# Two expert mixtures whose gate exponential moves from ScalarE to GpSimd as a power of e

## The chip, the cores and the metric

The kernel runs on the 8 cores of one Trainium2 chip. Every core computes two of the sixteen sequences (512 tokens of width 128), with its own copy of the weights, and the cores do not talk to each other. The metric is the time on the device, in microseconds (us), of the slowest core. A core has TensorE (PE, matrix products into the PSUM banks; its weight loads are listed as PEld), VectorE (DVE), ScalarE (ACT), GpSimd (POOL) and SyncE (SP, which issues most DMAs). Each engine works through its own list of instructions in order, and semaphores tie the lists together.

## The reference, cut to what matters

Eight layers follow one another: attention, mixture, attention, mixture, selective scan, mixture, window attention, FP4 MLP, each as `x = layernorm(x + layer(x))`. The change concerns the first mixture (layer 2) and the third (layer 6). Both route every token to 2 of 8 experts:

```
first:  logits = gelu(x @ wg1 + bg1) @ wg2           # [tokens, 8]
        p      = softmax(logits)                     # over all 8
        gates  = p at the two largest logits, 0 elsewhere
        y      = sum_r gates_r * gelu(x @ w_in[r]) @ w_out[r]
third:  logits = x @ gate_w.T                        # [tokens, 8]
        gates  = exp of the two largest logits, divided by their own sum, 0 elsewhere
        y      = shared expert(x) + sum_r gates_r * silu(x @ w1[r].T) @ w2[r].T
```

In both the exponential is taken of the logits less their maximum in the token. The kernel runs every expert on every token and multiplies by the gate, which is zero for most.

## The kernel before, in words

`Program.build` runs the layers as stages, one block of the five engine lists each, with a meeting of all engines between two blocks. The tags are a0 (head attention), f0 (first mixture), a1, f1 (second mixture), m2 (selective scan), f2 (third mixture), a3, f3. A stage also carries the weight loads and weight splits of the stages after it (`ahead`).

`mixture` writes f0, f1 and f2. Tokens lie along the 512 columns of a bank, the hidden width along the 128 partitions. A unit k is 128 hidden rows of one expert: f0 has 8 experts of 2 units (16), f2 has 9 experts of 4 units (36). TensorE makes unit k from three products of 128x512 (`hidden`, lines 947 to 963: high and low parts of weight and input), and takes it outward three units later with three more (`outward`, line 995). Between them ScalarE applies the activation in the bank (line 907), a high part `hh` is rounded by VectorE (line 1169) or, in some units, by ScalarE (line 918), and VectorE takes the low part `hl` as the difference (line 1178). Four banks hold hidden units, so `hidden(k)` waits for `hl` of unit k - 4, and `outward(k)` waits for `hl` of unit k.

The gates are made beside the first units. TensorE makes the logits (in f0 behind a hidden layer of 32 rows that ScalarE passes through Gelu, line 888). VectorE copies them, subtracts the maximum into `ta` (line 1091), marks the largest (`choose_first`, lines 1100 to 1103), and the second largest (`choose_second`, lines 1109 to 1112, which overwrites `ta`). ScalarE takes the exponential of `ta` into `te` (`score`, line 892): in f0 behind the activation of unit 0, in f2 ahead of it. VectorE multiplies, sums, divides and writes `G` (`set_gates`, lines 1115 to 1120), in f0 behind `hl` of unit 1, in f2 behind `hl` of unit 0. TensorE turns `G` (`gates_turned`, line 978, with six filler products in front of it, in unit 5 of f0 and unit 4 of f2), ScalarE copies the result, VectorE subtracts the low part (`low_gates`, line 1125), and from then on TensorE spreads one expert's gate over the partitions at a time (`gate`, line 993). All of these sit at fixed places of the engines' lists: an engine that waits for the gates holds up everything behind it on its own list.

GpSimd's list in a mixture has the low parts of the later experts' weights (`low`, line 861, each waiting for ScalarE's `split`, line 884), the sums of gated outputs (line 871), and at the end of a stage the reciprocal root of the variance as a power (`Tail.pool`, line 124, of 2 or 4 columns). SP issues the remaining experts' weights at the start of the stage.

ScalarE holds one table of functions at a time. A load (ACT_TABLE_LOAD) is put by the compiler in front of the first activation whose function the table at hand lacks; Copy and Identity need none. In f0 the order Gelu, Exp, Gelu makes three loads. In f2 the first Exp finds the table that the scan left behind, and the Silu behind it has a load.

Of the kernel before, what the change touches and what calls it, by code (L numbers as in the profile page):

```python
# [12 lines left out]
ALU = mybir.AluOpType  # L13
ACT = mybir.ActivationFunctionType
AX = mybir.AxisListType

P = 128
# [4 lines left out]
KC = T // P  # L22
NTILE = NTOK // P
LN_EPS = 1e-5
NI = 352
WIDE = (NI + P - 1) // P * P

# [159 lines left out]
class Program:  # L187
# [154 lines left out]
    def head_attention(self, sb):  # L342
# [50 lines left out]
        def main(load):  # L393
# [15 lines left out]
            score = [bA[0][:, H * H:], bC[0][:, H * H:], bA[1][:, H * H:], bB[0][:, 0:H * H]]  # L409
# [45 lines left out]
            def scalar(act, ahead):  # L455
                load.scalar(act)
                act.wait_ge(vec_loaded, 16)
                for s in range(S):
                    act.wait_ge(lat_ps[s], 1)
                    act.activation(lat_h[s][:], bB[s][0:DL, 0:T], ACT.Identity, bias=vec[0:DL, 2:3]).then_inc(lat_half[s], 1)  # L460
                for s in range(S):
                    for t in range(KC):
                        n = s * KC + t
                        act.wait_ge(tok_ps, n + 1)
                        if n == BY_POOL:
                            act.activation(qtok[:].rearrange("p h d -> p (h d)"), tok[n][:, 0:D], ACT.Copy)
                        act.activation(key_view(n), tok[n][:, D:2 * D].rearrange("p (g d) -> p g d", g=H),
                                       ACT.Copy).then_inc(tok_kept, 1)
                for s in range(S):
                    act.wait_ge(v_ps[s], 1)  # L470
                    act.activation(qkv[s][:, 2, :], bB[s][:, T:2 * T], ACT.Identity, bias=vec[:, 5:6]).then_inc(v_done[s], 1)
                ahead(act, slice(0, 1))
                for n in SHIFTED:
                    act.wait_ge(shifted, at(SHIFTED, n))
                    act.activation(pe_[:, n, :, :], s_[:, n, :, :], ACT.Exp, scale=SCALE).then_inc(exp_done, 1)
                    if n == SHIFTED[1]:
                        ahead(act, slice(1, None))
                for s in range(S):
                    act.wait_ge(ont_ps[s], 1)
                    act.activation(ot[s][:], bB[s][:, 0:T], ACT.Copy).then_inc(ont_kept[s], 1)  # L480
                for s in range(S):
                    tail[s].act(act)
# [217 lines left out]
    def mixture(self, sb, router, act_fn, n_shared, ht, rms=False, biases=False, latent=False,  # L700
# [6 lines left out]
        NR = 8  # L707
# [16 lines left out]
        def sem(name):  # L724
            return self.semaphore(f"{tag}_{name}")
# [62 lines left out]
                                                    (setup_scalar, idle, idle)))  # L788

        def main():  # L790
            V, ta, te, tb_, s1, s2 = (sb(n, [P, NTILE, NR]) for n in ("V", "ta", "te", "tb", "s1", "s2"))
            m1, m2 = sb("m1", [P, NTILE]), sb("m2", [P, NTILE])
            gst = sb("gst", [2 * GK, NB], F32R)
            hh, hl = sb("hh", [P, HR, NB], F32R), sb("hl", [P, HR, NB], F32R)
            gsb, tmp, acc = sb("gsb", [P, GB, NB]), sb("tmp", [P, 2, NB]), sb("acc", [P, NB])
# [7 lines left out]
            if latent:  # L803
# [9 lines left out]
            h_ps, h_act, h_high, h_high_act, h_split, o_ps, o_read = (sem("hidden_ready"), sem("hidden_activated"),  # L813
                                                          sem("hidden_high"), sem("hidden_high_by_scalar"),
                                                          sem("hidden_split"), sem("out_step"), sem("out_gated"))
            acc_done, last_gated = sem("acc_done"), sem("last_expert_gated")
            if rms:
                rh_done, rl_done = sem("rms_high"), sem("rms_low")

# [36 lines left out]
                ahead(sp, slice(1))  # L856

            def gpsimd(pool, ahead):
                def low(e):
                    pool.wait_ge(w_high, e - EARLY + 1)  # L860
                    pool.tensor_tensor(w_l[:, e % WR, :], w_in[:, e % RAW, :], w_h[:, e % WR, :].bitcast(F32),  # L861
                                       ALU.subtract).then_inc(w_low, 1)

                for e in range(NE):
                    if e + EARLY < NE:
                        low(e + EARLY)
                    r = e - n_shared
                    if acc_count(r) > 1 and 0 <= r < NR - 1:
                        pool.wait_ge(o_read, r + 1)
                        pool.wait_ge(acc_done, acc_count(r) - 1)  # L870
                        pool.tensor_tensor(acc[:], acc[:], tmp[:, r % 2, :], ALU.add).then_inc(acc_done, 1)  # L871
                    for k in range(e * ht, (e + 1) * ht):
                        ahead(pool, pieces(k))
                ahead(pool, slice(1))
                for s in range(S):
                    tail[s].pool(pool)

            def scalar(act, ahead):
# [10 lines left out]

                def score():  # L890
                    act.wait_ge(shifted, 1)
                    act.activation(te[:], ta[:], ACT.Sigmoid if router == "sigmoid" else ACT.Exp).then_inc(exp_done, 1)

                def rms_high(g):
                    if g:
# [2 lines left out]

                if rms:
                    rms_high(0)  # L900
                if router != "mlp":
                    score()
                for k in range(NU):
                    e, j = divmod(k, ht)
                    act.wait_ge(h_ps, k + 1)
                    hidden = ps[bH[k % HP]][:]
                    act.activation(hidden, hidden, act_fn, bias=b1[:, k:k + 1] if biases else 0.0).then_inc(h_act, 1)  # L907
                    if k == 0 and router == "mlp":
                        score()
                    if rms and k == 3:  # L910
                        rms_high(1)
                    if small and j == ht - 1 and e + EARLY < NE:
                        split(e + EARLY)
                    if rounded_by_scalar(k):
                        act.wait_ge(h_act, k + 1)
                        if k >= HR:
                            act.wait_ge(o_ps, k - HR + 1)
                        act.activation(hh[:, k % HR, :], hidden, ACT.Copy).then_inc(h_high_act, 1)  # L918
                    if k == GT:
                        act.wait_ge(gt_ps, 1)  # L920
                        act.activation(gst[:], ps[bR][0:2 * GK, :], ACT.Copy).then_inc(gt_high, 1)
                    for r in range(NR):
                        if gate_at(r) == k:
                            act.wait_ge(gbc_ps, r + 1)
                            if r >= GB:
                                act.wait_ge(o_read, r - GB + 1)
                            act.activation(gsb[:, r % GB, :], ps[bG][:], ACT.Copy).then_inc(gbc_kept, 1)
                    if j == ht - 1 and e + EARLY < NE and not small:
                        split(e + EARLY)
                    ahead(act, pieces(k))  # L930
                    if n_shared and k == n_shared * ht + LAG - 1:
                        if biases:
                            act.wait_ge(bias_ps, 1)
                        else:
                            act.wait_ge(o_ps, n_shared * ht)
                        act.activation(acc[:], ps[bO[0]][:], ACT.Copy).then_inc(acc_done, 1)
# [131 lines left out]
            def vector(dve, ahead):  # L1068
# [34 lines left out]
                    link(v.tensor_tensor(s1[:], tb_[:], wide(m2), ALU.is_equal))  # L1103

                def choose_second():
                    if router != "sigmoid":
                        dve.wait_ge(exp_done, 1)
                    vals = te if router == "sigmoid" else V
                    link(v.scalar_tensor_tensor(ta[:].rearrange("p t r -> p (t r)"), s1[:].rearrange("p t r -> p (t r)"), -3e38,
                                                vals[:].rearrange("p t r -> p (t r)"), ALU.mult, ALU.add))  # L1110
                    choose(ta, s2)
                    link(v.tensor_tensor(s1[:], s1[:], s2[:], ALU.add))

                def set_gates():
                    link(v.tensor_tensor(ta[:], te[:], s1[:], ALU.mult))
                    link(v.tensor_reduce(m1[:], (ta if router == "logits" else te)[:], AX.X, ALU.add))
                    link(v.reciprocal(m2[:], m1[:]))
                    link(v.tensor_tensor(ta[:], ta[:], wide(m2), ALU.mult))
                    for u in range(2):
                        m = v.tensor_copy(G[:, :, u, n_shared:NE], ta[:])  # L1120
                    m.then_inc(g_done, 1)
# [603 lines left out]
    def selective_scan(self, sb):  # L1725
# [9 lines left out]
        def sem(name):  # L1735
            return self.semaphore("m2_" + name)
# [30 lines left out]
        def main():  # L1767
# [41 lines left out]
            def scalar(act, ahead):  # L1809
# [28 lines left out]
                for q in range(NQ):  # L1838
# [7 lines left out]
                    if k == 0:  # L1846
                        act.wait_ge(c_ps, n + 1)
                        if n >= 2:
                            act.wait_ge(hc_done, 2 * n - 2)
                        act.activation(cs[:, n % 2, :], ps[bC[n % 2]][:], ACT.Copy).then_inc(c_kept, 1)  # L1850
                for s in range(S):
                    tail[s].act(act)

# [607 lines left out]
```

## Time and profile before

| what | value |
|---|---|
| runs | 483.16, 483.71, 502.96 us; median 483.71 us |
| the profiled execution | span 480.7 us on the slowest core (core 1), 475.9 us on the quickest |
| its own time | only the span is recorded; the median of the runs stands 3.0 us above it |
| busy share of the span | PE 90%, DVE 80%, ACT 49%, POOL 42% |
| the first mixture on core 1 | from about 48.6 to 91.2 us |
| the third mixture on core 1 | from about 361.3 to 428.2 us |

The span runs from the first to the last instruction of the slowest core. The shares are averages over eight stages that differ, so they say little of one stage; the start of the two mixtures is read from timelines. In a timeline a row is one instruction or a run of equal ones: start in the span, duration, engine, line, what it writes and reads. A bracket at the end is the engine's idle time just before it and what ended that.

### The profile page before, as it was taken

The page shows a single profiled execution, that of the slowest core. Times are in us where ns is not written, and L with a number is a line of the kernel's source. Part 1 is how long each engine was busy: PE and PEld are TensorE (multiplying, and loading weights), DVE is VectorE, ACT ScalarE, POOL GpSimd, SP SyncE. Part 2 cuts the span into 40 slices and gives each one's busy share as a digit, 9 for nine tenths or more (in the row PEclk, how much of TensorE's full clock was granted, in tenths as well). Part 3 has the DMA queues.
Part 4 walks back from the last instruction along what each step waited for, and adds up shares of the span by engine and source line. Part 5 has one row for each costly group of instructions (what it writes and reads, how often), then busy time and mean ns, then how long its engine had stood idle before and what let it go on. Part 6 is the DMA issues. An engine that isn't in the chain of part 4 may idle for free. (4 is left out here: it accounts for less than half of the span.)

```text
span 480.7 us, 6909 instructions; the slowest of 8 cores (475.9 to 480.7 us)
## 1 busy us (share of the span) xinstructions
PE 434.6 (90%) x2358; PEld 319.9 (67%) x2358; DVE 384.9 (80%) x761; ACT 234.1 (49%) x411; POOL 201.9 (42%) x188
## 2 busy tenths in 40 slices
PE   8989899879999998999999975988878999988894
PEld 6877556768898998877777742322246777766663
DVE  5987587759888855498888689999977988858895
ACT  3350964144444435277766286555515777523120
POOL 2883244245445422423664341777731455332101
PEclk9998999989999999989999995699999999999899
DMA  6830300320000000026230060000002230000000
GB/s 144 261 111 2 88 0 1 109 79 1 0 1 1 3 1 23 9 95 164 87 98 1 0 155 0 1 0 0 1 0 94 83 117 0 0 2 0 2 1 22
DMA packets 10875, 21.15 MB, mean 44 GB/s; under 512 B 3060, under 2 KB 5720, under 8 KB 10776
## 3 DMA queue, kind: packets, MB, share of 16 engines
q1 hardware_dynamic: 10376, 18.72, 13.0%
q0 software_dynamic: 320, 1.84, 1.7%
q8 instruction: 19, 0.31, 0.2%
q14 instruction: 16, 0.13, 0.1%
q10 hardware_dynamic: 144, 0.15, 0.1%
HBM read 20.44 MB, written 0.26 MB: 43 GB/s over the span
## 5 line engine op out<-in xcount | busy, mean ns | idle before, releaser
L1178 DVE TENSOR_TENSOR f_hl<-bank,f_hh 128x512 fp32r<-128x512 f32 x92 | 63.1, 689 | 3.9 <-ACT f_hh L918 1.5
L861 POOL TENSOR_TENSOR f_w_l<-f_w_in,f_w_h 128x1024 fp32r<-128x1024 f32 (+1 forms) x19 | 41.0, 2160 | 48.1 <-ACT f_w_h L884 48.1
L1169 DVE CAST f_hh<-bank 128x512 fp32r<-128x512 f32 x66 | 45.5, 689 | 10.1 <-ACT bank L907 8.7
L284 PE MATMUL bank<-still 128*128 128x256 bf16 x394 | 51.4, 284 | 1.4 <-POOL still L324 1.1
L1805 POOL TENSOR_TENSOR m_hc<-m_h,m_cs 128x512 f32<-128x512 f32 x31 | 39.4, 1270 | 24.3 <-DVE m_h L1974 24.3
L871 POOL TENSOR_TENSOR f_acc<-f_acc,f_tmp 128x512 f32<-128x512 f32 x20 | 25.8, 1290 | 50.4 <-DVE f_tmp L1140 50.4
L284 PEld LDWEIGHTS bank<-still 128*128 128x128 bf16 x394 | 39.4, 102 | 10.3 <-issue 3.1
L1896 PE MATMUL bank<-m_hc,idF 128*128 128x512 f32 x64 | 38.3, 697 | 8.6 <-POOL m_hc L1805 8.6
L1380 POOL TENSOR_TENSOR a_up_in<-a_up_in 128x256 f32<-128x256 f32 x32 | 23.9, 760 | 49.3 <-DVE a_up_in L1643 49.2
L62 PE MATMUL bank<-f_hh,f_w_h 128*128 128x512 f32 x92 | 40.7, 442 | 3.3 <-DVE f_hl L1178 3.3
L907 ACT ACTIVATE bank<-bank 128x512 f32<-128x512 f32 x52 | 30.1, 584 | 22.5 <-PE bank L963 22.5
L1974 DVE TENSOR_TENSOR_SCAN m_h<-bank,m_dbu 128x512 f32<-128x512 f32 x32 | 38.7, 1212 | 0.0
L64 PE MATMUL bank<-f_hl,f_w_h 128*128 128x512 f32 x92 | 36.4, 395 | 0.0
L63 PE MATMUL bank<-f_hh,f_w_l 128*128 128x512 f32 x92 | 36.2, 393 | 0.0
L1844 ACT ACTIVATE bank<-m_delta,m_a 128x510 f32<-128x510 f32 x32 | 22.1, 690 | 26.2 <-DVE m_h L1974 24.0
L907 ACT ACTIVATE bank<-bank,f_b 128x512 f32<-128x512 f32 x40 | 26.4, 661 | 15.6 <-PE bank L963 15.1
L1402 ACT ACTIVATE a_pt<-bank 128x512 f32<-128x512 f32 x32 | 18.7, 594 | 25.7 <-PE bank L1524 25.7
L1539 PE MATMUL bank<-a_va,a_pt 128*128 128x65 f32 x256 | 31.0, 275 | 0.0
L1539 PEld LDWEIGHTS bank<-a_va,a_pt 128*128 128x128 f32 x256 | 29.8, 192 | 0.9
L1896 PEld LDWEIGHTS bank<-m_hc,idF 128*128 128x128 f32 x64 | 10.8, 204 | 28.7 <-POOL m_hc L1805 25.1
L1654 DVE TENSOR_REDUCE a_negm<-bank 128x2 f32<-128x512 f32 x32 | 22.0, 689 | 6.4 <-PE bank L1498 5.9
L62 PEld LDWEIGHTS bank<-f_hh,f_w_h 128*128 128x128 f32 x92 | 17.4, 189 | 13.4 <-DVE f_hl L1178 5.5
(377 smaller groups left out, 1107.2 us busy)
## 6 DMA issues: line engine op xcount, KB each, us to landing
f_w_in<-in_f_w SPq DMA_DIRECT2D x19, 512.0 KB, 5.2
a_up_in<-in_a_up SPq DMA_DIRECT2D x5, 512.0 KB, 7.3
f_w_in<-in_f_w SPq DMA_DIRECT2D x8, 256.0 KB, 5.2
m_sel<-in_m_sel POOLq DMA_DIRECT2D x1, 1024.0 KB, 10.5
f_sel<-in_f_sel POOLq DMA_DIRECT2D x3, 256.0 KB, 8.5
a_fw_in<-in_f_w SPq DMA_DIRECT2D x1, 576.0 KB, 4.1
a_cs<-in_a_cs SPq DMA_DIRECT2D x2, 256.0 KB, 6.7
a_wout<-in_a_wout SPq DMA_DIRECT2D x1, 512.0 KB, 9.0
```

The source lines that it names most:

```text
L62: nc.tensor.matmul(out, wh, xh, start=start, stop=False)
L63: nc.tensor.matmul(out, wl, xh, start=False, stop=False)
L64: return nc.tensor.matmul(out, wh, xl, start=False, stop=stop)
L284: self.nc.tensor.matmul(bank[:, 0:T], self.still[:, 0:P], self.still[:], start=True, stop=True)
L861: pool.tensor_tensor(w_l[:, e % WR, :], w_in[:, e % RAW, :], w_h[:, e % WR, :].bitcast(F32), ALU.subtract).then_inc(w_low, 1)
L907: act.activation(hidden, hidden, act_fn, bias=b1[:, k:k + 1] if biases else 0.0).then_inc(h_act, 1)
L1169: v.tensor_copy(hh[:, k % HR, :], hidden).then_inc(h_high, 1)
L1178: v.tensor_tensor(hl[:, k % HR, :], hidden, hh[:, k % HR, :].bitcast(F32), ALU.subtract).then_inc(h_split, 1)
L1539: m = nc.tensor.matmul(out, pt[:, n % NP, k * T + t * P:k * T + (t + 1) * P], va[:, k, h, :], start=(k == 0), stop=(k == KC - 1))
L1805: pool.tensor_tensor(hc[:, q % RC, :], h[:, q % RH, :], cs[:, n % 2, :], ALU.mult).then_inc(hc_done, 1)
L1896: nc.tensor.matmul(ps[bY[k]][:], self.idF[:], hc[:, q % RC, :], start=False, stop=(n == NST - 1)).then_inc(sum_done, 1)
L1974: v.tensor_tensor_scan(h[:, q % RH, :], dA[q % RA], dbu[:, q % RD, :], 0.0, ALU.mult, ALU.add).then_inc(h_done, 1)
```

## The change

The exponential of the first and the third mixture is taken by GpSimd, as e to the power of `ta`, with a tile that holds e in every element. ScalarE's `score` stays for the second mixture (Sigmoid) alone. `choose_second` writes to a new tile `left` instead of over `ta`, and its wait for the exponential moves to the head of `set_gates`. At the end of a0 ScalarE gets one Gelu of one column, and at the end of m2 one Silu of one column, both into a tile that nobody reads.

```
+E = 2.718281828459045
...
# head attention (a0), scalar, behind the softmax exponentials
+                act.activation(self.act_pad[:], self.mhalf[:, 0:1], ACT.Gelu)
...
# mixture
-            V, ta, te, tb_, s1, s2 = (sb(n, [P, NTILE, NR]) for n in ("V", "ta", "te", "tb", "s1", "s2"))
+            V, ta, te, tb_, left, s1, s2 = (sb(n, [P, NTILE, NR]) for n in ("V", "ta", "te", "tb", "left", "s1", "s2"))
+            if router != "sigmoid":
+                euler = sb("euler", [P, NTILE * NR])
...
             def gpsimd(pool, ahead):
+                if router != "sigmoid":
+                    pool.memset(euler[:], E).then_inc(base_set, 1)
+                    pool.wait_ge(base_set, 1)
+                    pool.wait_ge(shifted, 1)
+                    pool.tensor_tensor(te[:].rearrange("p t r -> p (t r)"), euler[:], ta[:].rearrange("p t r -> p (t r)"),
+                                       ALU.pow).then_inc(exp_done, 1)
...
-                    act.activation(te[:], ta[:], ACT.Sigmoid if router == "sigmoid" else ACT.Exp).then_inc(exp_done, 1)
+                    act.activation(te[:], ta[:], ACT.Sigmoid).then_inc(exp_done, 1)
...
-                if router != "mlp":
+                if router == "sigmoid":
                     score()
...
-                    if k == 0 and router == "mlp":
-                        score()
...
                 def choose_second():
+                    vals = te if router == "sigmoid" else V
+                    link(v.scalar_tensor_tensor(left[:].rearrange("p t r -> p (t r)"), s1[:].rearrange("p t r -> p (t r)"), -3e38,
+                                                vals[:].rearrange("p t r -> p (t r)"), ALU.mult, ALU.add))
+                    choose(left, s2)
+                    link(v.tensor_tensor(s1[:], s1[:], s2[:], ALU.add))
+
+                def set_gates():
                     if router != "sigmoid":
                         dve.wait_ge(exp_done, 1)
-                    vals = te if router == "sigmoid" else V
-                    link(v.scalar_tensor_tensor(ta[:].rearrange("p t r -> p (t r)"), s1[:].rearrange("p t r -> p (t r)"), -3e38,
-                                                vals[:].rearrange("p t r -> p (t r)"), ALU.mult, ALU.add))
-                    choose(ta, s2)
-                    link(v.tensor_tensor(s1[:], s1[:], s2[:], ALU.add))
-
-                def set_gates():
                     link(v.tensor_tensor(ta[:], te[:], s1[:], ALU.mult))
...
# selective scan (m2), scalar, behind the last decay
+                act.activation(self.act_pad[:], self.mhalf[:, 0:1], ACT.Silu)
```

## Rows read from the trace of the kernel before

**Rows 1.** Busy time in two stretches: us, then PE, PEld, DVE, ACT, POOL, clock.

```profile
46.00:88.00 42.00, 38.55 (x185) 26.91 (x184) 29.86 (x75) 24.43 (x42) 15.05 (x13) 1.00 0.09 26
361.00:432.00 71.00, 67.46 (x316) 51.30 (x314) 57.53 (x114) 42.35 (x73) 29.89 (x23) 1.00 0.15 50
```

**Rows 2.** Timeline of ScalarE, start of f0.

```profile
48.85 1.28 ACT L888 ACT_TABLE_LOAD   x1 [0.82 <-PEq L258]
50.15 0.68 ACT L888 ACTIVATE f_hid_r<-bank,f_bg 32x512 f32<-32x512 f32 x1
...
53.38 1.28 ACT L907 ACT_TABLE_LOAD   x1
...
55.69 0.59 ACT L918 ACTIVATE f_hh<-bank 128x512 fp32r<-128x512 f32 x1
```

**Rows 3.** Timeline of VectorE, start of f0.

```profile
52.42 0.19 DVE L1091 TENSOR_TENSOR f_ta<-f_V,f_m 128x32 f32<-128x32 f32 x1
...
56.98 0.19 DVE L1115 TENSOR_TENSOR f_ta<-f_te,f_s 128x32 f32<-128x32 f32 x1
...
58.94 0.69 DVE L1178 TENSOR_TENSOR f_hl<-bank,f_hh 128x512 fp32r<-128x512 f32 x1 [0.21 <-ACT f_hh L918]
...
60.98 0.68 DVE L1125 TENSOR_TENSOR f_gst<-bank,f_gst 32x512 fp32r<-32x512 f32 x1
```

**Rows 4.** Timeline of TensorE, start of f0.

```profile
49.35 0.39 PE L64 MATMUL bank<-XL,f_wrh 128*32 128x512 f32 x1
...
57.12 0.50 PE L62 MATMUL bank<-f_hh,f_w_h 128*128 128x512 f32 x1 [1.25 <-DVE f_hl L1178]
...
61.72 0.50 PE L993 MATMUL bank<-f_gst,f_sel 64*128 64x512 f32 x1 [0.43 <-DVE f_gst L1125]
```

**Rows 5.** GpSimd by line and shape: count, busy us, mean ns, idle before.

```profile
L871 POOL TENSOR_TENSOR f_acc<-f_acc,f_tmp 128x512 f32<-128x512 f32 x20 | 25.8, 1290 | 50.4 <-DVE f_tmp L1140 50.4
...
L124 POOL TENSOR_TENSOR f_rstd<-f_var,mhalf 128x2 f32<-128x2 f32 x6 | 4.2, 700 | 30.6 <-DVE f_var L304 30.5
...
L124 POOL TENSOR_TENSOR f_rstd<-f_var,mhalf 128x4 f32<-128x4 f32 x2 | 2.0, 1012 | 2.4 <-DVE f_var L98 2.4
```

**Rows 6.** Timelines of VectorE and GpSimd: a hand-over in the tail of m2.

```profile
357.28 0.17 DVE L304 TENSOR_SCALAR m_var<-m_meanvar 128x2 f32<-128x2 f32 x1
...
357.53 0.71 POOL L124 TENSOR_TENSOR m_rstd<-m_var,mhalf 128x2 f32<-128x2 f32 x1 [5.34 <-DVE m_var L304]
```

**Rows 7.** Timeline of ScalarE, start of f2.

```profile
363.98 1.28 ACT L907 ACT_TABLE_LOAD   x1
```

**Rows 8.** Timeline of VectorE, start of f2.

```profile
363.50 0.19 DVE L1091 TENSOR_TENSOR f_ta<-f_V,f_m 128x32 f32<-128x32 f32 x1
...
365.98 0.69 DVE L1169 CAST f_hh<-bank 128x512 fp32r<-128x512 f32 x1
...
367.31 0.18 DVE L1115 TENSOR_TENSOR f_ta<-f_te,f_s 128x32 f32<-128x32 f32 x1
...
369.09 1.29 DVE L1178 TENSOR_TENSOR f_hl<-bank,f_hh 128x512 fp32r<-128x512 f32 x2
```

**Rows 9.** Timeline of TensorE, start of f2.

```profile
367.45 0.50 PE L62 MATMUL bank<-f_hh,f_w_h 128*128 128x512 f32 x1 [1.53 <-DVE f_hl L1178]
...
369.98 0.48 PE L62 MATMUL bank<-f_hh,f_w_h 128*128 128x512 f32 x1
```

**Rows 10.** Timeline of ScalarE, end of a0.

```profile
33.50 0.38 ACT L480 ACTIVATE a_ot<-bank 128x256 f32<-128x256 f32 x1 [2.12 <-PE bank L563]
```

**Rows 11.** Tile f_w_in, first issue of f0 (48.85): us from issue to landing.

```profile
DMA to landing us min/median/max: 2.6/2.6/2.6
```

**Rows 12.** Windows of 2 us, PE alone: us, PE busy, clock, DMA share, GB/s.

```profile
104.00:106.00 2.00, 1.22 (x4) 0.60 0.00 0
106.00:108.00 2.00, 2.00 (x9) 0.55 0.00 0
...
366.00:368.00 2.00, 0.55 (x2) 1.00 0.11 45
```

More of the change, by code:

```diff
@@ L815, in main @@
                                                           sem("hidden_split"), sem("out_step"), sem("out_gated"))
-            acc_done, last_gated = sem("acc_done"), sem("last_expert_gated")
+            acc_done, last_gated, base_set = sem("acc_done"), sem("last_expert_gated"), sem("base_set")
             if rms:
```

## The prediction, made blind

> **What bounds the kernel now.** The windows by stage come first: TensorE is busy 38.55 of 42 us in the stretch of the first mixture and 67.46 of 71 us in that of the third [rows 1]. Once a mixture runs, TensorE sets its pace, and only its gaps can be won or lost. The timelines of the two starts show those gaps. In f0 TensorE stands 1.25 us before the outward products of unit 1 and 0.43 us before the first gate product, each time for VectorE [rows 4]. In f2 it stands 1.53 us, again for VectorE [rows 9]. So VectorE's list, in which the gates are made, sets the start of both stages, and I follow that list.
>
> **The pow.** This is the term that decides. GpSimd takes powers today at the end of the stages: 0.70 us for 2 columns, 1.01 us for 4 [rows 5]. That is 0.156 us for each further column, and 0.39 us that no column adds. The new one has 32: 0.39 + 32 x 0.156 = 5.4 us; the slowest pairing of single rows gives some 5.7. I take 5.5, an estimate from these rows by a straight line over eight times their width. From below, GpSimd's addition of 512 columns takes 1.29 us, at most 0.0025 us a column [rows 5]; at that price the 28 columns beyond the 4 add 0.07 us and the pow costs 1.1. From above, nothing in the trace excludes twice the line, 11 us, since the exponent now differs in every element. The row nearest to a pow of 32 columns is the pow of 4, so I stay with the line.
>
> By the Trainium skill (GPSIMD Engine Reference, section Performance versus the Vector engine) an elementwise instruction of two inputs on GpSimd takes about 2.6 cycles an element at 1.2 GHz; by that, as an estimate, 32 columns would cost 0.07 us beside the dispatch, and both waits below would vanish. The two pow rows contradict it for this operation, by some seventy times a column.
>
> **First mixture.** TensorE's last product of the router's hidden layer ends at 49.35 + 0.39 = 49.74 [rows 4]. ScalarE starts on it at 50.15, behind a table load that runs from 48.85 for 1.28 us [rows 2]. With the table already there it starts at about 49.77: 0.38 us won, and the logits and `ta` with it. `ta` is ready at 52.42 + 0.19 = 52.61 [rows 3], then at 52.23. A hand-over from VectorE to GpSimd takes 357.53 - (357.28 + 0.17) = 0.08 us [rows 6]; I take the same back. The pow runs from 52.31 to 57.81, and VectorE has it at 57.89.
>
> What would VectorE reach without that wait? The Exp, its load and the load back to Gelu (1.28 us at 53.38) leave ScalarE's list, whose rounding of unit 1 now starts at 55.69 [rows 2]; it would come some 2 us earlier, by about 53.6. VectorE then goes by its own work: ten small instructions at 0.22 (0.19 and the gap behind, [rows 3]), `hl` of unit 0 at 0.69 and of unit 1 at 0.6, from 52.23 on: set_gates could start at 55.7 against 56.98 [rows 3], 1.3 us earlier. It starts at 57.89 instead, 0.9 us later than before. Behind it wait, on VectorE, `hl` of units 2 and 3, rounding and `hl` of unit 4, and the low gates: 60.98 - 56.98 = 4.00 us, of which the 0.21 us of idle at 58.94 go, as ScalarE is early now: 57.89 + 3.79 = 61.68 against 60.98. The gate product at 61.72, which waits for the low gates, moves by **+0.7 us**, and everything behind it, since TensorE runs without a gap from there. Without the wait it would move by -1.3 - 0.2 = -1.5.
>
> **Third mixture.** The Silu load at 363.98 [rows 7] ends at 365.26; unit 0's activation behind it ends just before VectorE's cast at 365.98, which comes at the end of VectorE's own choosing [rows 8]. So its removal wins about nothing: VectorE is no earlier. `ta` is ready at 363.50 + 0.19 = 363.69; the pow runs from 363.77 to 369.27 and VectorE has it at 369.35. set_gates started at 367.31 [rows 8]: 2.0 us later. From there to the end of the next `hl` is 369.09 + 0.69 - 367.31 = 2.47 us, so TensorE's outward product of unit 1 comes at 369.35 + 2.47 + 0.05 = 371.87 against 369.98 [rows 9]: **+1.9 us**, with no later gap to take it back (3.5 us of gaps in 71, of which 1.53 lie ahead of the wait [rows 1, 9]).
>
> **Costed at nothing.** The Gelu at the end of a0 (1.28 and some 0.2 us) lies in ScalarE's idle 2.12 us before 33.50 [rows 10]; in a core where that gap were short it would cost the difference on the tail, at most 1.5. The Silu at the end of m2 has the whole tail of the scan. The memset of e runs before the logits. On GpSimd's list the low parts of the weights wait behind the pow; their first readers are units 8, well after. SP waits in f2 for these low parts before it issues weights that are rounded two experts later, so a delay under 1 us there is covered. ScalarE's weight split in f0 moves to about 53; its weights land at 48.85 + 2.6 = 51.45 [rows 11], else it would hold ScalarE back. The moved wait in choose_second was no wait before.
>
> **Sum.** 0.7 + 1.9 = +2.6 us: a span of 483.3 for 480.7. The median of the runs stands 3.0 above the span of the profiled execution, and 483.7 + 2.6 = **486.3 us**. With a pow of d us the sum is -1.5 + (d - 3.4) + (d - 3.6), each bracket counted only where positive: even at about 4.2 us.
>
> **Rivals.**
> *The pow is hidden* (ends faster): a pow of 32 columns costs hardly more than one of 4, its price being start-up. It decides below 4.2 us; at 1.1 neither VectorE waits, f0 gains 1.5, f2 nothing: 482.2 us. Against it: doubling the columns added 0.31 us to 0.70. For it: only two widths, both tiny. Chance 0.12. The Trainium skill's cycle count (GPSIMD Engine Reference, same section) would put the kernel here.
> *The pow is dearer*: 8 us and more, as the exponents are general. At 11 us, -1.5 + 7.6 + 7.4 = +13.5: 497.2 us. For it: the traced powers all have the exponent -0.5. Against: nothing measured. Chance 0.08, of which 0.04 beyond 9.1 us.
> *The clock drops as well*: TensorE gets new standstills of about 1 and 1.1 us in f0 and 0.9 and 0.7 us in f2. In a1, after such short ones, the granted clock was 0.60 and 0.55 over 4 us, the lower of its levels for most of it; yet after 1.45 idle us of 366 to 368 it was 1.00 [rows 12]. One drop costs 4 x 0.43 = 1.7 us where TensorE is the bound: 488.0, with two 489.7. Chance 0.25.
> *The table is not kept over the stage border*: the load returns to the start of f0, and `ta` with its pow is 0.38 us later: 486.7. Against: the first Exp of f2 has no load in front of it, the table came from the scan. Chance 0.05.
> My forecast as it stands: 0.50, by itself 484.5 to 488, for a pow of 4.6 to 6.4 us.
>
> **Range and chances.** From 482.0, which takes in the hidden pow, to 490.0, which takes in the dropped clock and a pow up to 7.4 us; outside lie the dearest pow and the scatter of a run. Two per cent is 9.7 us, about what a measurement of this kernel can tell from no change. Slower than 493.4 needs a pow over 9.1 us or one of 8 with a clock drop: 0.05. Faster than 474.0 none of the cases reaches: 0.01. Within: 0.94.
>
> **What would show it.** One GpSimd power of 32 columns in each of f0 and f2, 5 to 6 us long; VectorE idle before line set_gates starts with, released by GpSimd, about 2.2 us in f0 and 2.0 in f2; ScalarE without a table load in f0 and at the start of f2, one more at the end of a0 and m2; the hidden layer's Gelu 0.4 us earlier against its product; f0 0.7 and f2 1.9 us longer, other stages alike. A pow below 4.2 us, or VectorE without idle there, makes the forecast wrong; so does a gap further on that takes the delay back.

## The result, and the profile after

The changed kernel takes **493.13 us** (median of 4 runs, 491.45 to 493.78) against 483.44 us for the kernel before beside it: a ratio of **1.0203, 95% interval 1.0179 to 1.0227**, slower by 9.7 us where 2.6 were predicted and where the range ended at 490.0. The profiled execution has spans of 486.0 to 489.7 us by core, the longest again on core 1. That is 9.0 us over the span of before on the same core; the mean over the eight cores grew from 478.44 to 488.11, by 9.67. Some executions of a kernel find the cores of one die at a lower clock and take some per cent longer: the medians and the ranges in brackets are of all runs, while the ratios leave such executions out.

The first reading is by stage. Fixed instructions on TensorE mark the borders: the head of a mixture runs from its first router product to its first gate product. Means over the eight cores, in us:

| kernel | f0 head | f0 rest | a1 | f1 | m2 | f2 head | f2 rest | a3 and f3 |
|---|---|---|---|---|---|---|---|---|
| before | 12.83 | 29.81 | 109.72 | 73.10 | 84.65 | 12.81 | 54.17 | 51.95 |
| after | 15.06 | 30.13 | 110.33 | 74.32 | 84.58 | 18.36 | 54.16 | 52.53 |
| difference | +2.23 | +0.32 | +0.61 | +1.23 | -0.07 | +5.55 | -0.01 | +0.58 |

So three places grew that the prediction has to answer for: the start of f0 (+0.7 predicted), the start of f2 (+1.9 predicted), and f1, which the change was not thought to touch. (Two cores of before lose 0.85 us of f1 to a stretch of lower clock; the other six take 72.88 us.)

GpSimd's timeline, core 1 of the changed kernel (columns as in [rows 2]), shows the pow of either mixture and the instruction behind it:

```profile
52.46 5.43 POOL L867 TENSOR_TENSOR f_te<-f_euler,f_ta 128x32 f32<-128x32 f32 x1 [2.68 <-DVE f_ta L1100]
57.85 2.48 POOL L872 TENSOR_TENSOR f_w_l<-f_w_in,f_w_h 128x512 fp32r<-128x512 f32 x2
...
366.70 5.43 POOL L867 TENSOR_TENSOR f_te<-f_euler,f_ta 128x32 f32<-128x32 f32 x1 [1.32 <-DVE f_ta L1100]
372.09 2.33 POOL L872 TENSOR_TENSOR f_w_l<-f_w_in,f_w_h 128x1024 fp32r<-128x1024 f32 x1
```

The pow takes 5.43 us; the line through [rows 5] gave 5.4. At once behind it runs the split of the weights (`low`), which had come due during the pow and stood behind it on the list. In f0 these are two splits in 2.48 us; in the kernel before they began apart, with 1.37 us of rest between them:

```profile
55.87 1.26 POOL L861 TENSOR_TENSOR f_w_l<-f_w_in,f_w_h 128x512 fp32r<-128x512 f32 x1 [9.51 <-ACT f_w_h L884]
58.50 1.28 POOL L861 TENSOR_TENSOR f_w_l<-f_w_in,f_w_h 128x512 fp32r<-128x512 f32 x1 [1.37 <-ACT f_w_h L884]
```

VectorE's timeline on the same core answers [rows 3] and [rows 8]:

```profile
54.06 0.19 DVE L1087 TENSOR_TENSOR f_tb<-f_left,f_m 128x32 f32<-128x32 f32 x1
...
57.92 1.24 DVE L1124 TENSOR_TENSOR f_ta<-f_te,f_s 128x32 f32<-128x32 f32 x1 [2.04 <-POOL f_te L867]
59.20 0.19 DVE L1125 TENSOR_REDUCE f_m<-f_te 128x4 f32<-128x32 f32 x1
59.42 0.18 DVE L1126 RECIPROCAL f_m<-f_m 128x4 f32<-128x4 f32 x1
59.63 0.75 DVE L1127 TENSOR_TENSOR f_ta<-f_ta,f_m 128x32 f32<-128x32 f32 x1
...
372.16 2.32 DVE L1124 TENSOR_TENSOR f_ta<-f_te,f_s 128x32 f32<-128x32 f32 x1 [1.92 <-POOL f_te L867]
374.51 0.19 DVE L1125 TENSOR_REDUCE f_m<-f_ta 128x4 f32<-128x32 f32 x1
374.73 0.18 DVE L1126 RECIPROCAL f_m<-f_m 128x4 f32<-128x4 f32 x1
374.94 0.19 DVE L1127 TENSOR_TENSOR f_ta<-f_ta,f_m 128x32 f32<-128x32 f32 x1
```

The waits for GpSimd are the predicted ones, 2.04 and 1.92 us, and in f0 they end at 57.92, where 57.89 was predicted. What is new stands in the second column. The two products of the gates, both with two inputs in SBUF, take 1.24 and 0.75 us in f0 and 2.32 and 0.19 us in f2, where [rows 3] and [rows 8] have 0.19 and 0.18. The long ones lie inside the splits and end with one: 57.85 + 2.48 = 60.33 holds both products of f0, 372.09 + 2.33 = 374.42 the first of f2 (it ends at 374.48). The reduction and the reciprocal, with one input each, ran beside the same splits at their usual time.

TensorE's timeline, core 1, against [rows 4] and [rows 9]:

```profile
60.74 0.63 PE L991 MATMUL bank<-idF,f_G 128*64 128x128 f32 x4 [2.47 <-DVE f_G L1129]
...
63.97 0.50 PE L1002 MATMUL bank<-f_gst,f_sel 64*128 64x512 f32 x1 [0.97 <-DVE f_gst L1134]
...
375.49 0.63 PE L991 MATMUL bank<-idF,f_G 128*64 128x128 f32 x4 [2.86 <-DVE f_G L1129]
376.81 0.50 PE L63 MATMUL bank<-f_hh,f_w_h 128*128 128x512 f32 x1 [0.69 <-DVE f_hl L1187]
...
377.94 0.63 PE L968 MATMUL bank<-XH,f_w_h 128*128 128x512 f32 x1
...
382.74 0.49 PE L1002 MATMUL bank<-f_gst,f_sel 64*128 64x512 f32 x1
```

TensorE stands 2.47 us before the turning of the gates in f0 and 2.86 us in f2. Behind the second standstill a product of 128x512 takes 0.63 where others in the stage take 0.39. The windows say why: TensorE's granted clock (the figure behind the five busy times) is at its lower level, 1.2 GHz or 0.50 of full speed, until about 380.5.

```profile
376.00:378.00 2.00, 1.31 (x6) 0.96 (x5) 1.93 (x5) 0.59 (x1) 0.00 (x0) 0.80 0.50 195
378.00:380.00 2.00, 2.00 (x6) 1.61 (x5) 1.97 (x3) 0.54 (x1) 0.00 (x0) 0.50 0.00 0
380.00:382.00 2.00, 2.00 (x9) 1.57 (x8) 1.90 (x3) 0.59 (x2) 0.00 (x0) 0.85 0.00 0
```

All eight cores show such a stretch at this place; in the kernel before the clock there is 1.00 throughout.

ScalarE's timeline, core 1, shows the preload where the change put it, at the end of a0, and against [rows 2] and [rows 7] starts of f0 and f2 without a table load:

```profile
31.46 1.28 ACT L479 ACT_TABLE_LOAD   x1
32.75 0.20 ACT L479 ACTIVATE act_pad<-mhalf 128x1 f32<-128x1 f32 x1
33.57 0.38 ACT L482 ACTIVATE a_ot<-bank 128x256 f32<-128x256 f32 x1 [0.61 <-PE bank L565]
...
49.85 0.68 ACT L899 ACTIVATE f_hid_r<-bank,f_bg 32x512 f32<-32x512 f32 x1 [1.75 <-PE bank L65]
...
366.70 1.98 ACT L918 ACTIVATE bank<-bank 128x512 f32<-128x512 f32 x3 [3.06 <-PE bank L972]
```

The preload still ends in idle time, 0.61 us of it left over from the 2.12 of [rows 10]. The other one, of Silu, runs in the tail of m2, at 352.73.

Last, f1. A whole expert of four units lies between two gate products. TensorE's gate products in the middle of f1, core 1, first before and then after:

```profile
229.61 0.50 PE L993 MATMUL bank<-f_gst,f_sel 64*128 64x512 f32 x1
...
235.67 0.50 PE L993 MATMUL bank<-f_gst,f_sel 64*128 64x512 f32 x1
```

```profile
232.14 0.50 PE L1002 MATMUL bank<-f_gst,f_sel 64*128 64x512 f32 x1
...
238.33 0.50 PE L1002 MATMUL bank<-f_gst,f_sel 64*128 64x512 f32 x1
```

6.06 us became 6.19, with no idle time and the clock at 1.00. The instructions of f1 are the same; what differs is that `left`, a tile of 128 bytes in each partition, is declared in f1 as well. By the addresses of the compiled programs f1's moving tiles (the operands that TensorE streams past the weights) lie 128 bytes lower than before, while its weights stay. In f0 and f2 the change adds two such tiles, `left` and `euler`, together 256 bytes, and there the pace behind the first gate product stayed (29.82 us on the cores without a low clock, 54.16).

### The profile page after: what moved, and what is told of

It reads as the page before. It is cut to its first block and busy times, and to the rows that moved or that the text cites. A ratio compares the mean times of both kernels' runs of the same rounds, so it can differ in the third digit from the quotient of the medians.

```text
span 489.7 us, 6912 instructions; the slowest of 8 cores (486.0 to 489.7 us)
## 1 busy us (share of the span) xinstructions
PE 435.4 (89%) x2358; PEld 318.5 (65%) x2358; DVE 387.7 (79%) x761; ACT 232.3 (47%) x409; POOL 213.5 (44%) x192
```

## The experiments

The theory had four parts: **(1)** the wait for the pow, as predicted; **(2)** the splits that start when the pow ends and hold VectorE's products of two SBUF inputs; **(3)** the lower clock behind the longer standstill of f2; **(4)** the new place of f1's tiles. The rival to 2 and 3 was a dearer wait for the pow with everything else following from it; the rival to 4 was some other effect of the changed program.

### The splits wait until the gates are done

```
                                        ALU.pow).then_inc(exp_done, 1)
+                    pool.wait_ge(g_done, 1)
```

> GpSimd waits for the gates (g_done) after its power, so that its weight split (low) no longer starts beside set_gates. Theory A (the split holds up VectorE's products of two SBUF operands: in the changed kernel they took 1.24 and 0.75 us in f0 and 2.32 us in f2 where 0.19 is usual): these products go back to 0.19, the head of f0 (first router product to first gate product) falls from 15.0 to about 13.4 us, that of f2 from 17.8-19.2 by 2.1 us, and by some 1.5 more if the shorter standstill spares the clock; median about 489.4 us, 487.9 with the clock spared. Theory B (a product is slow because it reads what GpSimd has just written): the first product of set_gates stays at 1.2 and 2.3 us, median 493 us.

Measured: 485.58 us (485.14 to 486.36), ratio 1.0061 (1.0044 to 1.0077). The head of f0 is 13.41 us on every core (15.02 on the cores of after without a low clock), that of f2 14.67 on most. VectorE's first gate product is back to its usual time, though it still waits as long for the pow:

```profile
58.72 0.19 DVE L1125 TENSOR_TENSOR f_ta<-f_te,f_s 128x32 f32<-128x32 f32 x1 [2.05 <-POOL f_te L867]
...
369.79 0.19 DVE L1125 TENSOR_TENSOR f_ta<-f_te,f_s 128x32 f32<-128x32 f32 x1 [1.92 <-POOL f_te L867]
```

One waiting instruction gives back about 7 of the 9.7 us (the ratio falls from 1.0203 to 1.0061, and 1.42% of 483 is 6.9). The median is 2.3 us below the 487.9 expected with the clock spared: beside the two heads, a1 came out 0.96 us shorter on the mean of the cores, f0 behind its head 0.33 and f1 0.29, and these were not expected. In f0 the wait gives back 15.02 - 13.41 = 1.61 us, exactly what the two products had over their usual time, 1.05 + 0.56. The low clock in f2 went with it: the windows of all eight cores have 1.00 from 366 to 384 us. Part 2 is shown; that a product is slow because it reads what GpSimd has just written is excluded, as it still reads that and takes 0.19 us.

### A cheap operation in place of the pow

```
-                                       ALU.pow).then_inc(exp_done, 1)
+                                       ALU.add).then_inc(exp_done, 1)
```

(on top of the run above)

> As e1, with an addition in the place of the power (the gates are then other numbers; nothing else is left out): GpSimd's instruction costs about 0.3 us for 5.4. Theory A: VectorE waits for it nowhere; the head of f0 is about 11.3 us (12.83 before, less the 1.5 that ScalarE's loads cost), that of f2 12.8 as before; f1 stays slow at 74.3; median about 483.4 us. The wait for the power is then e1 less e2, 2.2 us in f0 and 1.9 in f2. Rival (what ScalarE gave up was hidden anyway): head of f0 12.8, median 485 us.

Measured: 482.76 us (482.02 to 491.19), ratio 1.0009 (0.9993 to 1.0024). GpSimd's row, core 1:

```profile
52.30 0.25 POOL L867 TENSOR_TENSOR f_te<-f_euler,f_ta 128x32 f32<-128x32 f32 x1 [2.68 <-DVE f_ta L1101]
```

The heads are 11.27 and 12.79 us. So the pow's wait costs 13.41 - 11.27 = 2.14 us in f0 and 14.67 - 12.79 = 1.88 in f2; predicted were 0.7 + 1.5 = 2.2 and 1.9. The gain from the table loads, without the wait, is 12.83 - 11.27 = 1.56 in f0, predicted 1.5, and none in f2. Part 1 and the gains stand as predicted. Of the 1.56 us that f0 gained, f1 takes back 0.97 on the mean of the cores; the 0.6 us that are left do not stand out of the interval.

### More filler products ahead of the gates in f2

```
-                self.keep_running(ps[bR if router == "mlp" else bG], 6)
+                self.keep_running(ps[bR if router == "mlp" else bG], 6 if router == "mlp" else 30)
```

(the changed kernel otherwise)

> The changed kernel, with 30 filler products for 6 ahead of the turning of the gates in f2, so that TensorE works through the 2.9 us in which it waits for the gates. Theory A (this standstill drops the granted clock to 0.5 for about 3.4 us right behind it, on every core): no low clock behind 372 us, the head of f2 16.3 us for 17.8 to 19.2, median about 491.3 us. Rival (the low clock comes from elsewhere, as from the tail of the scan): low clock and head of f2 as in the changed kernel, median 493.1 us.

Measured: 491.54, 491.64, 499.1 and 499.34 us. No ratio is on record for it, so it is read from its stages. TensorE's timeline and one window, core 1:

```profile
370.39 3.45 PE L285 MATMUL bank<-still 128*128 128x256 bf16 x30
374.08 0.63 PE L991 MATMUL bank<-idF,f_G 128*64 128x128 f32 x4 [0.24 <-DVE f_G L1129]
...
379.78 0.50 PE L1002 MATMUL bank<-f_gst,f_sel 64*128 64x512 f32 x1
```

```profile
376.00:378.00 2.00, 2.00 (x10) 1.63 (x9) 1.93 (x4) 0.58 (x1) 0.00 (x0) 1.00 0.00 0
```

The fillers run through the standstill, the clock stays at 1.00 (2.4 GHz) on every core, and the way from the turning of the gates to the first gate product takes 379.78 - 374.08 = 5.70 us where core 1 of after needs 382.74 - 375.49 = 7.25. The head of f2 is 16.80 us on seven cores: that is 14.67 + 2.13, the splits' cost alone (2.32 against 0.19 for the product). The changed kernel has 17.75 to 19.23, so the lower clock costs 1.0 to 2.4 us by core. Part 3 is shown, and the expected 16.3 was half a microsecond low: without the fillers VectorE's stall is all of the rest.

### The second mixture without the extra tile

```
-            V, ta, te, tb_, left, s1, s2 = (sb(n, [P, NTILE, NR]) for n in ("V", "ta", "te", "tb", "left", "s1", "s2"))
+            V, ta, te, tb_, s1, s2 = (sb(n, [P, NTILE, NR]) for n in ("V", "ta", "te", "tb", "s1", "s2"))
+            left = ta if router == "sigmoid" else sb("left", [P, NTILE, NR])
```

(the changed kernel otherwise)

> The changed kernel, but f1 has no tile left and reuses ta as before, so that its tiles behind it lie 128 bytes off and where they lay before. Theory A (the place of the moving operands sets the pace of f1's products, 0.227 us each before, 0.232 after): f1 falls from 74.3 to 72.9 us on all cores, other stages unchanged, median about 491.7 us. Rival (f1's pace came from the state of the chip in those runs): f1 74.3, median 493.1 us.

Measured: 491.42 us (490.9 to 492.67), ratio 1.0184 (1.0163 to 1.0204). f1 takes 73.18 us on every core against 74.32; an expert takes 6.07 us again. Behind a0 the other stages kept their lengths within 0.2 us on the mean, but for f2's head with its low clock (17.98 against 18.36). The 0.3 us to 72.88 are spent at the end of f1, where TensorE waits 0.60 us for its own sequencer before the first product of m2; the kernel before and every run with the waiting splits have 0.31 there. It is 0.60 in the three kernels whose splits run right behind the pow (this one, the changed kernel and the one with more fillers). What sets that wait stays open.

### The kernel before with an unused tile in f1, 128 and 256 bytes

```
+            if router == "sigmoid":
+                shift = sb("shift", [P, 32])      # 128 bytes; [P, 64] for 256
```

> The kernel before with one unused tile of 128 bytes a partition in the second mixture, so that the tiles behind it move by 128 bytes; no instruction differs. If the place of the moving tiles against the weights sets the pace of the products, four units of the second mixture take 6.20 us in place of 6.07, the stage 74.0 to 74.3 us in place of 72.9, and the kernel before grows by 1.0 to 1.3 us. Rival: the slower pace came from something else in the changed kernel (its other instructions, or the clock), and then the stage stays at 72.9 us and the time at that of before.

> The kernel before with one unused tile of 256 bytes in the second mixture, twice that of the run that made the stage 74.0 us. If the place within 256 bytes sets the pace, the stage is back at 72.9 us and the time at that of before. Rival: any shift from the old place costs, or the cost grows with it; then 74.0 us or more, and the kernel before plus 1 us.

Measured: with 128 bytes 484.04 us (483.32 to 485.58), ratio 1.0017 (1.0005 to 1.0029), with 256 bytes 483.17 us, ratio 1.0007 (0.9991 to 1.0023). f1 takes 74.01 us with the first and 72.88 with the second, on the mean of the cores. TensorE's gate products, core 1, with 128 bytes and with 256:

```profile
228.43 0.50 PE L995 MATMUL bank<-f_gst,f_sel 64*128 64x512 f32 x1
234.62 0.50 PE L995 MATMUL bank<-f_gst,f_sel 64*128 64x512 f32 x1
```

```profile
228.97 0.50 PE L995 MATMUL bank<-f_gst,f_sel 64*128 64x512 f32 x1
235.04 0.50 PE L995 MATMUL bank<-f_gst,f_sel 64*128 64x512 f32 x1
```

6.19 and 6.07 us for the same instructions. A tile that nobody touches slows the stage by 1.1 us, and twice that tile does not: part 4 is shown. Three places were tried: 0 and 256 bytes are quick, 128 is slow.

### The same idea used on f2

```
+            if router == "logits":
+                shift = sb("shift", [P, 48])      # 192 bytes, in the kernel before
```

> The kernel before with one unused tile of 192 bytes a partition in the third mixture, so that the hidden tiles hh and hl lie at the same place within 256 bytes as the weights; no instruction differs. If equal places make a product of 128x512 take 0.227 in place of 0.2325 us, the 108 outward products gain 0.6 us: the third mixture behind the first gate product takes 53.6 in place of 54.15 us, and the time falls by 0.6 us. Rival: only the products whose moving tile and weights both changed in the second mixture (the inward ones too) show it, or it is not the equality that counts; then 54.15 us and no change.

Measured: 482.86 us (481.3 to 521.63), ratio 0.9987 (0.9974 to 1.0000). f2 behind its first gate product takes 54.01 us on every core instead of 54.17: 0.16 us, a quarter of what was expected. That the ratio comes to the expected 0.6 us is chance: no other stage was touched. That equal places of weights and moving tiles give the quick pace is thereby not borne out; the place counts, but which rule it follows stays open.

### Both mendings together

```
+            left = ta if router == "sigmoid" else sb("left", [P, NTILE, NR])
...
+                    pool.wait_ge(g_done, 1)
```

> The changed kernel with both mendings: GpSimd's first weight split waits until the gates are done, and the second mixture reuses its old tile, so that its tiles lie where they lay before. If the split's stall and the placement are separate and complete causes of what the wait for the power does not explain, the time is the 485.6 us of the run with the wait on the split less the 1.2 us that the placement was worth, 484.4 us, and 1.7 us above the kernel before; the first gate product comes 13.4 us after the first router product in the first mixture and 14.7 us in the third, and a unit group of four takes 6.07 us in the second mixture. Rival: the extra tile is not the cause in the second mixture when the rest is mended, and the time stays at 485.6 us.

Measured: 484.22 us (483.71 to 518.8), ratio 1.0025 (1.0011 to 1.0039). The heads are 13.41 and 14.67, f1 72.89 us on every core: all parts but the pow's wait are gone. By core means the span is 480.91, 2.47 above before, beside 0.58 + 1.86 in the two heads and the prediction's own +2.6. That the whole span agrees so closely is partly luck: a1 is 0.5 us shorter than before and the last stages 0.5 us longer. The slowest core grew less, 1.2 us by the ratio: in a1 a core takes about 109.0 or about 110.4 us from run to run, in this kernel's profile 109.0 on seven cores, in that of before on four, and that moves the slowest core by as much as the effect.

### Another way round the table loads

After Gelu, Tanh may need no load of its own (the run below decides), and e^x is (1 + t)/(1 - t) with t = tanh(x/2). In the kernel before, with the Gelu preload at the end of a0:

```
+                    if router == "mlp":
+                        act.activation(te[:], ta[:], ACT.Tanh, scale=0.5).then_inc(exp_done, 1)
+                        return
...
                 def set_gates():
+                    if router == "mlp":
+                        link(v.tensor_scalar(tb_[:], te[:], -1.0, 1.0, ALU.mult, ALU.add))
+                        link(v.reciprocal(tb_[:], tb_[:]))
+                        link(v.scalar_tensor_tensor(te[:].rearrange("p t r -> p (t r)"), te[:].rearrange("p t r -> p (t r)"), 1.0,
+                                                    tb_[:].rearrange("p t r -> p (t r)"), ALU.add, ALU.mult))
```

> The kernel before with another way round the table loads of the first mixture: ScalarE keeps the scoring but takes Tanh of half the shifted logit, with Gelu's table loaded at the end of the stage in front, and VectorE makes the exponential as (1+t)/(1-t) with three small operations ahead of the gates; second and third mixtures are untouched. If the table loads are on the path of the first mixture, as the run with the cheap operation in place of the power says (1.56 us without the wait), the gain is that less three operations of 0.19 us and their links, about 0.6 to 0.8 us: the first gate product comes 12.0 to 12.3 us after the first router product in place of 12.83, and the time is 0.6 to 0.8 us under the kernel before. Rival: Tanh has a table of its own; then two loads of 1.28 us stand where they stood, and the time is that of before plus 0.6 us.

Measured: 484.19 us (483.12 to 518.96), ratio 1.0016 (1.0000 to 1.0031). There is no table load at the start of f0, so the rival falls, and yet the head is 14.26 us: 1.4 longer than before, where 0.6 to 0.8 less was expected. GpSimd's and VectorE's timelines, core 1:

```profile
54.01 1.29 POOL L862 TENSOR_TENSOR f_w_l<-f_w_in,f_w_h 128x512 fp32r<-128x512 f32 x1 [7.76 <-ACT f_w_h L885]
56.65 1.29 POOL L862 TENSOR_TENSOR f_w_l<-f_w_in,f_w_h 128x512 fp32r<-128x512 f32 x1 [1.34 <-ACT f_w_h L885]
```

```profile
54.05 1.30 DVE L1082 TENSOR_TENSOR f_tb<-f_ta,f_m 128x32 f32<-128x32 f32 x1
...
56.90 1.07 DVE L1120 TENSOR_SCALAR f_tb<-f_te 128x32 f32<-128x32 f32 x1
```

The same collision, without any pow. ScalarE is quicker, so the splits start earlier, at 54.01 in place of 55.87, and meet VectorE's choosing. The second operation held up has one input only. With the splits waiting, as above:

```
             def gpsimd(pool, ahead):
+                if router == "mlp":
+                    pool.wait_ge(g_done, 1)
```

> The kernel before with Tanh in place of the exponential in the first mixture, as in the run where that gave a gate product at 14.26 us, and with GpSimd's first two weight splits of that mixture waiting until the gates are done. If those splits (54.01 and 56.65 us there, beside operations of 1.30 and 1.07 us that take 0.19 us elsewhere) are all that held VectorE, the first gate product comes 14.26 less 1.11 and 0.88 us or more, about 12.0 to 12.3 us after the first router product, against 12.83 in the kernel before, and the time is 0.5 to 0.8 us under it. Rival: the chain through ScalarE and the three operations is itself longer, and the gate product stays above 12.83 us.

```profile
54.47 0.19 DVE L1084 TENSOR_TENSOR f_tb<-f_ta,f_m 128x32 f32<-128x32 f32 x1
...
56.20 0.17 DVE L1122 TENSOR_SCALAR f_tb<-f_te 128x32 f32<-128x32 f32 x1
```

Measured: 482.53 us (481.36 to 501.24), ratio 0.9988 (0.9974 to 1.0001); the head of f0 is 12.25 us on every core, 0.58 below before, and both operations have their usual time. The last run adds the 192 bytes of f2:

> The same with the unused tile of 192 bytes in the third mixture, which there was worth 0.15 us. If the two gains add, 0.6 to 1.0 us under the kernel before, a version that beats both. Rival: one of the gains is lost to a stall elsewhere, and the time is that of before.

Measured: **482.01 us** (480.96 to 515.66), ratio **0.9979 (0.9966 to 0.9993)**: 1.0 us under the kernel before, the quickest of all here. The two stages show 0.59 + 0.16 of it; the rest lies inside the interval.

## Why the prediction was wrong

**The pow's price: right.** 5.43 us against 5.4 to 5.5, from two widths an eighth of it and less. The Trainium skill's rule (GPSIMD Engine Reference, section Performance versus the Vector engine), which would have put it beside the addition's 0.25 us, does not hold for this operation.

**The waits for the pow: right.** VectorE idle 2.04 and 1.92 us; net +0.58 in f0 and +1.86 in f2, predicted +0.7 and +1.9. The removed loads are worth 1.56 in f0 and nothing in f2, as argued. The rivals of a hidden pow, a dearer pow and a table that is not kept fall with the rows shown.

**"On GpSimd's list the low parts of the weights wait behind the pow; their first readers are units 8, well after": the step that failed.** It asked who reads what the moved instruction writes, and that answer was right: no unit waited for the weights. It did not ask what the moved instruction meets where it now runs. The pow ends at the same moment for the split behind it and for VectorE's gate product, which both then start, and the split held the product for 1.05 + 0.56 us in f0 and 2.13 in f2. This is +3.7 us that the sum had at nothing. [Rows 3] hardly show it: the first gate product of before, at 56.98, met only the last 0.15 us of a split (55.87 + 1.26 = 57.13). But the trace of before had the price elsewhere. In a1 VectorE takes a difference of two SBUF inputs, 0.97 us beside a difference on GpSimd and 0.41 us when GpSimd is idle (core 1):

```profile
103.12 0.72 POOL L1384 TENSOR_TENSOR a_KL<-a_up_in,a_KH 128x256 fp32r<-128x256 f32 x1
103.16 0.97 DVE L1647 TENSOR_TENSOR a_QL<-a_up_in,a_QH 128x256 fp32r<-128x256 f32 x1
...
178.77 0.41 DVE L1647 TENSOR_TENSOR a_QL<-a_up_in,a_QH 128x256 fp32r<-128x256 f32 x1
```

The Trainium skill has a rule for this step (SBUF — State Buffer, section Who interferes with whom): VectorE and GpSimd share one pair of SBUF ports as an exclusive lock; a VectorE instruction with two SBUF inputs, or one in a two-port mode such as `tensor_scalar` can enter, is blocked for the whole of a GpSimd instruction that reads SBUF and started first, and one with a single input outside those modes is not. For the splits the trace agrees: products of two inputs were held to the end of a split, the `tensor_scalar` too (1.07 us against 0.17), reduction and reciprocal beside them not (0.19 and 0.18). For the pow it does not: it reads two SBUF tiles over 5.43 us, and the products of `choose_second` inside it took 0.19 us each.

**The clock as a rival at 0.25, one drop or two at 1.7 us: it dropped, but not for the standstills that were counted.** Those were the pow's alone. With the splits on top TensorE stood 2.86 us in f2, and the clock fell there on all cores for 1.0 to 2.4 us (1.6 on their mean); in f0, at 2.47 us, it cost 2.1 us on one core and up to 0.4 on two others. With the splits waiting TensorE stood only 0.87 us before the turning of the gates in f0 and 0.76 in f2 (core 1), and no low stretch followed on any core.

**"Other stages alike": missed.** Against the cores of before with a full clock in f1, the stage grew by 1.1 us through a tile of 128 bytes that it does not need, and by 0.3 us more at its end; on the mean of all cores by 1.2. The diff showed the tile in a declaration that all three mixtures share; the prediction read it as free.

Together: 0.58 + 1.86 for the pow, 1.61 + 2.13 for the splits, 1.6 + 0.4 for the clock and 1.2 in f1 make 9.4 of the 9.67 us by which the core means grew. What is left lies in a0, a1 and the last stages, where runs of any kernel here differ by that much. In a1, though, all eight cores have the low stretch of 3.4 us that four cores of before have, and so have all cores of the two other kernels whose splits run right behind the pow, but only some cores of every other kernel: whether the change brings it about is not shown. The upper end of the range, 490.0, held the pow with two clock drops but neither the splits nor f1.

## What to carry to other kernels

When a slow instruction is put on an in-order list, follow the instructions behind it to the place where they will now run, and ask there not only who reads their results but which engine's operations they overlap: a GpSimd stream that reads SBUF and starts at the moment when VectorE is released cost 3.7 us here, nearly as much as the 4.0 of the wait itself, and one wait that holds it until VectorE is done gave that back. Taking work off the critical path moves such a stream as well, which is how the kernel with Tanh, rid of its table loads, first came out with a slower first mixture. Look for such meetings in the trace at hand: this one had them in another stage. And a tile added in shared code moves every tile behind it: compare the pace of the stages that the change does not touch.

## What the runs showed of the hardware

- A pow on GpSimd costs by its columns: 0.70 us for 2 and 1.01 for 4 [rows 5], 5.43 for 32, while an addition of 32 columns takes 0.25.
- A VectorE `tensor_scalar` of 32 fp32 columns with one SBUF input was held up by a GpSimd split like a product of two inputs, 1.07 us against 0.17; products beside a pow were not held up at all.
- The same products of f1 run at 6.06 or 6.19 us an expert by the place of their moving tiles within 256 bytes: quick at the old place and at 256 bytes from it, slow at 128. Which rule the place follows is open. In f2 a move by 192 bytes gave 0.16 us in 54.
- Tanh after Gelu needed no table load on ScalarE.
